# Attention loop of a four-stage block: the q.k matmuls of two key steps in a row, then the value and ones matmuls of two

### What is the reference?

```python
x = x + attn(layernorm(x))
x = x + ffn(layernorm(x))
x = x + ssm(layernorm(x))
x = x + ffn(layernorm(x))

# in attn, T = 2048, K = 4, G = 4, H = 32
q = rms_norm(x @ q_kernel); k = rms_norm(x @ k_kernel); v = x @ v_kernel   # then rotary on q and k
logits = einsum('btkgh,bskh->bkgts', q * H**-0.5, k)
probs = softmax(logits, axis=-1)
encoded = einsum('bkgts,bskh->btkgh', probs, v)
return encoded.reshape(B, T, N * H) @ out_kernel
```

### What was edited?

TensorE's work is now ordered by pairs of steps: both halves of the logits of step n (even), both of step n + 1, then the values of the two steps before, then the ones matmuls if it is their turn. The queries' transposes and the projection keep their places in the order of the slots, ahead of the logits of an even step. On ScalarE the copy of a finished head's value accumulator (`save_pv`) comes after the exponentials of step 1 of the next head, and no longer after those of step 0.

```diff
@@ scalar engine
-                        if s == 0:
+                        if s == 1:
                             if g:
                                 save_pv(b, g - 1)
                             else:
...
@@ tensor engine
                         logits(b, n, 0)
-                        if n >= 2:
-                            values(b, n - 2)
-                        else:
-                            with pe.If(b > 0):
-                                values(b - 1, N + n - 2)
+                        logits(b, n, 1)
+                        if n % 2 == 0:
+                            continue
+                        for m in (n - 3, n - 2):
+                            if m >= 0:
+                                values(b, m)
+                            else:
+                                with pe.If(b > 0):
+                                    values(b - 1, N + m)
                         if n % QUAD == QUAD - 1:
                             i = n // QUAD - 1
                             if i >= 0:
                                 denominators(b, i)
                             else:
                                 with pe.If(b > 0):
                                     denominators(b - 1, QUADS - 1)
-                        logits(b, n, 1)
```

### Where does the old version spend its time?

One profiled execution on the slowest core, in us unless ns is written; L12 is line 12 of the kernel. 1 busy time (PEld: TensorE's weight loads), 2 busy tenths in 40 slices (PEclk: granted clock), 3 DMA queues, 4 the chain that ended last, 5 costly groups with the idle time before them and its releaser, 6 DMA issues. The chain is left out here.

```text
span 1985.0 us, 27776 instructions
## 1 busy us (share of the span) xinstructions
PE 1822.2 (92%) x9420; PEld 1196.6 (60%) x9420; DVE 1315.0 (66%) x1731; ACT 1017.8 (51%) x1369; POOL 468.9 (24%) x338
## 2 busy tenths in 40 slices
PE   6979999999999999799999768989888989799998
PEld 5743334334433443587888546766766767588886
DVE  6868886887788688345334478777778687443443
ACT  4568886886788688232222264354353543352221
POOL 5630000000000000142011246506417236361110
PEclk9989999999999999799999888998998989899999
DMA  2110001000100100331011230010010100331110
GB/s 94 36 43 1 1 2 43 1 1 2 43 1 2 64 1 1 130 109 57 13 63 64 78 109 1 28 37 11 21 32 11 53 0 21 122 112 64 64 43 22
DMA packets 36503, 79.38 MB, mean 40 GB/s; under 512 B 3376, under 2 KB 3504, under 8 KB 36272
## 3 DMA queue, kind: packets, MB, share of 16 engines
q1 hardware_dynamic: 36400, 78.00, 11.6%
HBM read 61.21 MB, written 16.78 MB: 39 GB/s over the span
## 5 line engine op out<-in xcount | busy, mean ns | idle before, releaser
L549 ACT ACTIVATE at_probs<-at_slot 128x1024 f32<-128x1024 f32 x512 | 496.6, 1029 | 128.7 <-PE at_slot L694 125.6
L694 PE MATMUL at_slot<-at_q_stack,k_stack 128*128 128x512 f32 x1024 | 318.5, 425 | 6.1 <-ACT at_probs L549 5.0
L694 PEld LDWEIGHTS at_slot<-at_q_stack,k_stack 128*128 128x128 f32 x1024 | 168.2, 188 | 245.0 <-ACT at_probs L549 184.9
L588 DVE TENSOR_TENSOR at_sums<-at_sums,at_probs 128x2048 f32<-128x2048 f32 x128 | 295.1, 2305 | 16.7 <-ACT at_probs L549 14.6
L1098 PE MATMUL f_gu_ps<-f_u_hi,f_gu_hi 128*128 128x512 f32 x704 | 281.6, 400 | 10.4 <-issue 7.2
L1098 PE MATMUL f_gu_ps<-f_u_lo,f_gu_hi 128*128 128x512 f32 x704 | 281.4, 400 | 0.0
L705 PE MATMUL at_pv<-at_probs,v_all 128*32 128x512 f32 x2048 | 272.7, 605 | 0.1
L588 DVE TENSOR_TENSOR at_sums<-at_probs 128x2048 f32<-128x2048 f32 x64 | 146.8, 2294 | 104.5 <-ACT at_probs L549 104.5
L1026 DVE SCALAR_TENSOR_TENSOR f_h<-f_gu_ps,f_scale,f_act_g 128x512 f32<-128x512 f32 x88 | 66.0, 750 | 215.2 <-ACT f_act_g L967 215.0
L967 ACT ACTIVATE f_act_g<-f_gu_ps,f_scale 128x512 f32<-128x512 f32 x88 | 60.6, 689 | 236.4 <-PE f_gu_ps L1098 236.4
L1098 PEld LDWEIGHTS f_gu_ps<-f_u_hi,f_gu_hi 128*128 128x128 f32 x704 | 134.4, 191 | 44.0 <-issue 9.2
(11 more groups left out here) (228 smaller groups left out, 3252.4 us busy)
## 6 DMA issues: line engine op xcount, KB each, us to landing
f_stage<-w_ffn SPq DMA_DIRECT2D x22, 512.0 KB, 3.8
f_stage<-w_ffn SPq DMA_DIRECT2D x22, 256.0 KB, 4.0
qkv_x<-x SPq DMA_DIRECT2D x16, 256.0 KB, 2.6
at_y<-x SPq DMA_DIRECT2D x4, 1024.0 KB, 5.5
x_next<-x_after_attention SPq DMA_DIRECT2D x4, 1024.0 KB, 7.9
f_y<-x_after_attention SPq DMA_DIRECT2D x4, 1024.0 KB, 5.6
x_next<-x_after_ffn SPq DMA_DIRECT2D x4, 1024.0 KB, 6.8
ss_res<-x_after_ffn SPq DMA_DIRECT2D x16, 256.0 KB, 2.6
```

Source lines behind the costliest of these rows:

```text
L549: act.activation(wide, slots[i % 3][:, :, :].rearrange("p h t -> p (h t)"), ACT.Exp, scale=SCALE).then_inc(exp_done, 1)
L588: dve.tensor_tensor(acc[:, :], first, probs[:, n % RING, :], ALU.add).then_inc(dve_added, 1)
L694: last = pe.matmul(slots[i % 3][:, h, :], k_stack[:, g, s * P:(s + 1) * P], q_stack[g % 2][:, 2 * half + h, :], start=True, stop=True)
```

### How long did it take before?

| | before |
|---|---|
| time, median of 3 runs | 1989.42 us (1987.59 to 1991.19) |
| the profiled execution | 1986.7 us, span 1985.0 us |
| logits matmuls and exponentials, first to last start | 122 to 796 us of the span |
| PE busy in 135 to 798 us | 653.88 of 663.00 us |
| ACT busy in 135 to 798 us | 527.04 us |
| DVE busy in 135 to 798 us | 538.11 us |
| granted TensorE clock there | 1.00 |
| exponential (L549) | 512 of them, mean 1029 ns |

### What happened to the run time?

New time over old: 1.015, so slower.

The kernel takes 2019.74 us (2018.92 to 2020.71), against 1990.31 us for the kernel before on the same chips: 1.015 times as long, 95% interval 1.0132 to 1.0168. That is 29 us slower.

A forecast was written before the change was run, and what follows sets the result against it. The prediction took TensorE to bound plain key steps. 96 plain pairs (21 us) and 32 with a transpose (26 us) add 47 us, taken as 43 us because some hides under existing waits: 2032 us, between 2010 and 2050.

The forecast's parts named there:

- TensorE bounds a plain step, and one pair of turns is worth 0.43 us: Plain key steps: TensorE sets the 2.13 us per step; dropping one logits-values-logits pair of turns saves 0.43 us off 4.26 us.
- The fourth half must wait for the first exponential, and would start at 1.92 us: Fourth logits half of a pair: with three slots it starts at 1.92 us (0.77 plus 1.15), instead of near 1.3.
- A plain pair takes 4.48 us, 0.22 us more than before: Two key steps without a query transpose: 4.48 us, 0.22 us more; 96 such pairs add 21 us.
- A pair with a transpose takes 5.96 us, 0.82 us more: Pairs with a query transpose, which takes a slot too: 5.96 us against 5.14 us; 32 such pairs add 26 us.
- Some of it hides under waits that exist already; 2032 us: Whole kernel: of 47 us added, some hides under existing waits, so 43 us is taken, giving 2032 us.
- The other side, 55 us faster, if the wait proved mostly hidden: Fourth half's wait mostly hidden: the full 0.43 us per pair gives 55 us back, 1935 us; chance of faster 0.07.

### Why was the prediction right?

The kernel took 2019.74 us against 1990.31. The main cause is that the new order writes four PSUM slots in a row where there are three (a half, two logits matmuls, fills one slot, and a pair of key steps has four halves). TensorE stands still ahead of the fourth half of the logits until ScalarE has exponentiated the first, and the values of two steps then stand between this half and the next one, so that ScalarE runs dry. With six small slots in place of three of the same size, and nothing else changed, the same order took 1934.29 us against 2018.43 us, and a pair of key steps 3.91 us against 4.52. In the old order six slots changed nothing (1987.75 us, a pair 4.25 us). So the wait of the new order costs 0.61 us per pair, and fewer turns (TensorE's changes from logits to values and back) give 0.34 us back; 0.27 us per pair is lost. The 96 pairs without a transpose of queries lose about 25 us by that, of some 33 us that all pairs lose in the profiled executions; the medians of the two kernels lie 29 us apart.

Step by step, as the prediction had it:

- **TensorE bounds a plain step, and one pair of turns is worth 0.43 us.** The bound holds: TensorE was busy for 653.88 of 663.00 us, and the old order with six slots did not move. The turns were over-sized: the prediction split 1.13 us for four logits matmuls with 0.213 us each. With six slots eight of them in one row took 2.06 us to the values, so one takes 0.233 us (0.93 us for four), and a turn to the values 0.20 us and not 0.28. With 0.15 us for the way back that is 0.35 us, and 0.34 us was measured. The Trainium skill ("TensorE: Matmul & The Clock Gate", section "Wait — 56ns, not 53.3ns?") gives 215.7 ns from start to start of 512-column matmuls back to back at the full clock. Here, with fp32r operands and a weight load ahead of each, it was 233 ns, and the measurement decides; what makes the difference no run shows.
- **The fourth half must wait for the first exponential, and would start at 1.92 us.** Right in kind; it starts at 1.99 us, and with six slots, where nothing holds it, at 1.50 us. The two parts of the 1.92 us were both off: the exponential comes later (0.91 us, not 0.77) and frees its slot sooner (1.08 us, not 1.15, which had been read from VectorE's start and not from TensorE's). The way from the first logits to their exponential was taken as 0.77 us, from a step in which ScalarE waited at the *second* half of a step. After the change it waits at the *first* half, whose exponential has three waits and not one; the wait for the logits came first, and the two others were worked off only after it, which makes 0.91 us. The trace has two records of ScalarE's sequencer there, register operations (`ALU_OP`) from the program lines of the two further waits, 0.15 and 0.08 us ahead of the exponential and after the logits. With the wait for the logits put last the way was 0.76 us, the pair took 4.37 us instead of 4.52, and the kernel 2006.78 us. This order of waits is 13 us of the loss of 29 us. The Trainium skill ("Perfetto Trace Analysis", section "Identifying Dependency Chains") says that an instruction that waits on several engines may have extra wait instructions ahead of it. The trace agrees in kind: the two register operations stand there, for waits that the program itself writes one by one.
- **A plain pair takes 4.48 us, 0.22 us more than before.** Measured 4.52 us and 0.27 us more. That the sum came so close is partly luck, for its errors offset each other: 0.14 us too little up to the exponential, 0.07 us too much from there to the fourth half, and 0.05 us too much from the fourth half to the values (0.66 us, not 0.71).
- **A pair with a transpose takes 5.96 us, 0.82 us more.** Over-sized, and this is the term that made 2032 us too high. The first such pair of a head takes 5.64 us, 0.51 us more: the copy of the transposed queries starts 1.13 us after the transposes, not 1.35, and the exponential frees its slot in 1.07 us, not 1.15. The 1.35 us was a misreading and not another behaviour: before the change the copy started at 426.44 us, and the prediction counted from the first weight load of the transposes, which ran beside the last logits matmul, and not from the first transpose:

```profile
425.09 1.02 PEld L682 LDWEIGHTS at_slot<-ident,at_q_rows 128*128 128x128 f32 x8
425.32 1.04 PE L682 MATMUL at_slot<-ident,at_q_rows 128*128 128x128 f32 x8
```

From the latter it was 1.12 us. The second such pair takes 6.50 us against 6.53, no loss at all. Before the change it held a wait of its own: TensorE's ones matmuls stood until VectorE's reciprocal of the last head's sums had been made (15 such waits of up to 0.4 us before, none after), and the pair was 0.55 us longer than a pair's 4.25 us, the ones' 0.85 us and the transpose's 0.88 us add up to. The prediction did not have this wait. It went with the new order, and not because that order is slow: with six slots, where a pair takes 3.91 us, it was gone as well. The 32 pairs with a transpose lost 8 us together, where the sum had 26.
- **Some of it hides under waits that exist already; 2032 us.** Measured 2019.74 us, inside the range of 2010 to 2050. The pairs without a transpose lost about 25 us (forecast 21), the transpose pairs 8 (forecast 26). For hidden time 4 us had been taken off, without a wait being named; the 0.55 us of the pair with the reciprocal's wait, which the new order does not have, come to 8 us.
- **The other side, 55 us faster, if the wait proved mostly hidden.** With three slots it is not hidden at all. With six slots, so without the wait for a slot, the new order took 53 us less than the old one (1934.29 against 1987.75 us). That this matches 55 us is luck: the turns gave 44 us (0.34 us per pair, not 0.43), and some 10 us came from the wait for the reciprocal, which the forecast did not have.

The cost of the order is no matter of the pairing as such, nor of the later copy of the value accumulator. With the fourth half put between the values of the two steps, both of these as in the changed kernel, the plain pair was back at 4.26 us and the kernel took 2000.16 us. It stayed 10 us above the kernel before, 6 us of it in the first pair with a transpose of each head, where that order still uses four slots in a row.

The Trainium skill ("Perfetto Trace Analysis", section "Optimization Strategy") says that the same gap again and again on an engine that should be saturated can mean that SBUF or PSUM has no room for the next tile. The trace agrees: TensorE's 0.33 us gap ahead of the fourth half is in every plain pair after the change, and with six slots it is gone.

### What carries over to other kernels?

Before issues of one kind are put in a row to save turns between kinds, count how many buffers the row writes: with one more than there are, the whole latency of the reader (first write to first release, here 1.99 us) must fit beside the row, and what follows the row is added to it. Price a latency from an instruction with the same waits as the one that will stand on the path, and let the wait that comes last in time come last in the program. A transpose or a projection that shares the buffers counts in the row too.

### What did the runs show of the hardware?

A 512-column logits matmul with fp32r operands took 0.233 us from start to start at the full clock, not the 0.213 us that the forecast took. One pair of turns between the logits and the values, which run on 32-column tiles, cost 0.34 us (4.25 against 3.91 us per pair of steps, both with six slots). A stop has a price beyond its length: in the single records of the trace the second logits matmul after a turn, or after the wait ahead of the fourth half, started 0.34 us after the first, where within a row it is 0.23 us. So the fourth half started 0.49 us late (1.99 against 1.50 us), but the pair took 0.61 us more. The two further waits of ScalarE, already met, cost 0.15 us (0.91 against 0.76 us) when they stood behind the one that came last, and nothing when they stood ahead of it.
